# Local attention with a token shift: where the shifted, turned rows are written

## The edit

ScalarE's evacuation now writes `uT` already shifted, in two instructions of 64 partitions, before each site (`tr_act`, n 0 and 1) and in `x_out` of the first layer. VectorE zeroes the first column of each sequence once per site. The `hT` buffers, the copies, their semaphore and GpSimd's clearing of the buffers are gone; TensorE's projections read `uT`, in layer 1 after a wait for ScalarE.

```diff
@@ setup2_pool
-            zeros = [hT[n][:, :] for n in range(2)]
-            for z in zeros:
-                pool.memset(z, 0.0)
@@ tr_dve
+            if n in SHIFTED:
+                dve.memset(uT[64:128, :].rearrange("p (b k) -> p b k", k=SEQ)[:, :, 0:1], 0.0)
@@ tr_act
+        SHIFTED = (0, 1)
+
+        def turned_out(act, dst, src, shifted):
+
+            if not shifted:
+                return act.activation(dst, src, ACT.Copy)
+            to, fr = (v[64:128, :].rearrange("p (b k) -> p b k", k=SEQ) for v in (dst, src))
+            act.activation(dst[0:64, :], src[0:64, :], ACT.Copy)
+            return act.activation(to[:, :, 1:SEQ], fr[:, :, 0:SEQ - 1], ACT.Copy)
+
-                act.activation(uT[:, c * CH:(c + 1) * CH], B[c][:, :], ACT.Copy).then_inc(s.uT_ready, 1)
+                turned_out(act, uT[:, c * CH:(c + 1) * CH], B[c][:, :], n in SHIFTED).then_inc(s.uT_ready, 1)
@@ lo_pe
             def hT_of(q):
-                return hT[(q // 2) % 2][:, (q % 2) * P:(q % 2 + 1) * P]
+                return uT[:, q * P:(q + 1) * P]
             def k_proj(q):
                 n = tb + q
-                pe.wait_ge(s.hT_ready, hb + q // 2 + 1)
+                if l:
+                    pe.wait_ge(s.xT_done, hb - NBATCH + q // 2 + 1)
@@ lo_dve
-            def shifted(b):
-                src = uT[:, b * SEQ:(b + 1) * SEQ]
-                h = hT[b % 2]
-                if l:
-                    dve.wait_ge(s.xT_done, hb - NBATCH + b + 1)
-                if b > 1:
-                    dve.wait_ge(s.v_ps, tb + 2 * b - 2)
-                    dve.wait_ge(s.q_ps, tb + 2 * b - 2)
-                dve.tensor_copy(h[0:64, :], src[0:64, :])
-                dve.tensor_copy(h[64:128, 1:SEQ], src[64:128, 0:SEQ - 1]).then_inc(s.hT_ready, 1)
@@ lo_dve step
-                if has(2) and q % 2 == 0:
-                    shifted((q + 2) // 2)
@@ ff_act x_out
-                act.activation(uT[:, b * SEQ:(b + 1) * SEQ], MX[:, 0:SEQ], ACT.Copy).then_inc(s.xT_done, 1)
+                turned_out(act, uT[:, b * SEQ:(b + 1) * SEQ], MX[:, 0:SEQ], not l).then_inc(s.xT_done, 1)
@@ site_dve
-            lo1.shifted(0)
```

More of the change, by code:

```diff
@@ L45 @@
 inv_b u_stored inv_ps st_y2 st_y3 ld_x consts wt_ready ld_first ld_vec ld_late ld_w1 vec_ps ph_pe ph_act
-ph_dve ph_pool x_new stats_raw stats_ready rs_var rs_ready ln_done ln_ps hT_ready q_ps k_ps v_ps vx1 sqk_done
+ph_dve ph_pool x_new stats_raw stats_ready rs_var rs_ready ln_done ln_ps q_ps k_ps v_ps vx1 sqk_done
 rq_ab rk_ab qr_ready kadd_ready vx0 ssk_raw ss_ready rn_ready rn_self kr_ready qT_ps qT_ready kT_ps kT_ready
@@ L192, in build @@
         stg_flat = stg[:, :, :].rearrange("p t d -> p (t d)")
-        hT = [sb(f"hT{n}", [P, SEQ]) for n in range(2)]
         kT = [cut(n * 1024, 4, SEQ) for n in range(2)]
@@ L577, in build @@
         LoPe = namedtuple("LoPe", "step k_proj q_proj q_turn k_turn")
-        LoDve = namedtuple("LoDve", "step shifted rope squares")
+        LoDve = namedtuple("LoDve", "step rope squares")
         LoAct = namedtuple("LoAct", "step square qk_out")
@@ L809, in step @@
                     maxima(q)
-            return LoDve(step, shifted, rope, squares)
+            return LoDve(step, rope, squares)
         def lo_act(act, l, pb):
```

## What the kernel has to compute

```python
def shift_token(t):
    t1, t2 = jnp.split(t, 2, axis=-1)
    t2 = jnp.pad(t2, ((0, 0), (1, 0), (0, 0)))[:, :-1]
    return jnp.concatenate([t1, t2], axis=-1)

def _layer(x, wqkv, qs, ksc, wo, lg, lb, w1, b1, w2, b2):
    h = shift_token(x)
    q, k, v = jnp.split(h @ wqkv, 3, axis=-1)
    ...   # 8 heads of 64: l2norm, scales, rotary, windows of 64 keys and the 64 before them
    x = x + o @ wo
    h = shift_token(x)
    ...   # layernorm, GEGLU, x = x + h @ w2 + b2
```

## Where the time went without the edit

| what | value |
| --- | --- |
| median of 3 runs | 1526.61 us (1523.53 to 1527.84) |
| the profiled execution: its own time, its span | 1514.81 us, 1513.0 us |
| mean granted clock of TensorE in it | 0.921 |
| busy over the span: PE, DVE, ACT, POOL | 1221.5, 1029.3, 838.4, 810.2 us |
| `hT` copies, L747 (x32): shortest, median, longest | 273, 858, 1306 ns |
| `hT` copies, L748 (x32): shortest, median, longest | 291, 1261, 1311 ns |
| 30 to 190 us, attention of site 0, layer 0 | DVE busy 134.75, PE 140.05, ACT 119.04, POOL 116.21 us; clock 0.95 |
| 245 to 400 us, attention of site 0, layer 1 | DVE busy 130.42, PE 134.33, ACT 122.56, POOL 113.26 us; clock 0.98 |
| 650 to 820 us, attention of site 1, layer 0 | DVE busy 137.76, PE 145.18, ACT 127.69, POOL 118.49 us; clock 0.93 |
| 870 to 1030 us, attention of site 1, layer 1 | DVE busy 134.51, PE 140.77, ACT 125.63, POOL 110.95 us; clock 0.98 |

### Profiler output for the unedited kernel

One profiled execution on the slowest core, in us unless ns is written; L12 is line 12 of the kernel. 1 busy time (PEld: TensorE's weight loads), 2 busy tenths in 40 slices (PEclk: granted clock), 3 DMA queues, 4 the chain that ended last, 5 costly groups with the idle time before them and its releaser, 6 DMA issues. The chain is left out here.

```text
span 1513.0 us, 36644 instructions
## 1 busy us (share of the span) xinstructions
PE 1221.5 (81%) x12613; PEld 901.2 (60%) x12614; DVE 1029.3 (68%) x2606; ACT 838.4 (55%) x2434; POOL 810.2 (54%) x862
## 2 busy tenths in 40 slices
PE   3888988889888899769898889889699916477983
PEld 1556675666665555436666756668399804347983
DVE  4888857999675566569995699968734346675434
ACT  1677855888634444448886478874345511132552
POOL 2867726877455334067773577744257720014773
PEclk9999999999999999979999999999799957877997
DMA  6001100011100000000111000112267520004674
GB/s 199 9 19 22 23 18 10 16 23 22 29 11 2 3 3 3 2 1 16 23 23 29 11 15 22 23 25 68 56 188 222 172 61 0 0 29 146 205 208 138
DMA packets 69840, 79.22 MB, mean 52 GB/s; under 512 B 26598, under 2 KB 49829, under 8 KB 69541
## 3 DMA queue, kind: packets, MB, share of 16 engines
q1 hardware_dynamic: 64037, 65.49, 15.5%
q0 software_dynamic: 5632, 11.55, 2.9%
HBM read 55.52 MB, written 8.91 MB: 43 GB/s over the span
## 5 line engine op out<-in xcount | busy, mean ns | idle before, releaser
L922 POOL TENSOR_TENSOR rnp<-ss,mhalf 128x16 f32<-128x16 f32 x64 | 186.7, 2918 | 85.9 <-DVE ss L770 85.4
L1996 DVE SCALAR_TENSOR_TENSOR act_b<-bank,vec,gl 128x128 f32<-128x128 f32 x264 | 76.7, 345 | 144.7 <-ACT gl L1819 110.7
L1743 PE MATMUL bank<-arena 128*128 128x128 f32 x1056 | 138.8, 283 | 2.9 <-DVE act_b L1996 1.4
L1743 PEld LDWEIGHTS bank<-arena 128*128 128x128 f32 x1056 | 130.0, 198 | 9.6 <-issue 4.0
L2038 POOL DMA_INDIRECT arena<-u_rows,inv_u x88 | 86.8, 986 | 87.9 <-DVE inv_u L1967 41.8
L854 ACT ACTIVATE pA<-bank,nb,rn 128x128 f32<-128x128 f32 x256 | 113.2, 465 | 5.7 <-DVE nb L781 5.7
L854 ACT ACTIVATE pB<-bank,nb,rn 128x128 f32<-128x128 f32 x256 | 113.2, 462 | 5.3 <-DVE nb L781 4.6
L1819 ACT ACTIVATE gl<-bank,vec 128x128 f32<-128x128 f32 x264 | 77.8, 365 | 68.5 <-PE bank L1743 63.8
L821 ACT ACTIVATE arena<-bank 128x512 f32<-128x512 f32 x128 | 77.0, 603 | 69.4 <-DVE ss L765 53.5
L597 PE MATMUL bank<-arena,hT 128*128 128x512 f32 x128 | 76.6, 683 | 48.0 <-DVE hT L748 47.1
L1543 DVE TENSOR_REDUCE act_b<-bank 128x2 f32<-128x512 f32 x128 | 79.5, 684 | 46.6 <-PE bank L1432 46.6
(11 more groups left out here) (327 smaller groups left out, 3329.3 us busy)
## 6 DMA issues: line engine op xcount, KB each, us to landing
arena<-in_L_ffn_We SPq DMA_DIRECT2D x88, 384.0 KB
arena<-arena SPq DMA_DIRECT2D x64, 128.0 KB, 2.3
arena<-in_L_ffn_We SPq DMA_DIRECT2D x3, 768.0 KB, 7.3
arena<-U SPq DMA_DIRECT2D x32, 64.0 KB
u_rows<-U SPq DMA_DIRECT2D x2, 1024.0 KB, 5.2
U<-y_rows SPq DMA_DIRECT2D x4, 512.0 KB, 5.4
uT<-y_rows SPq DMA_DIRECT2D x4, 512.0 KB, 6.2
arena<-U SPq DMA_DIRECT2D x32, 63.5 KB
```

Source lines behind the costliest of these rows:

```text
L922: pool.tensor_tensor(rnp[:, :], ss[:, 1, :], mhalf[:, :], ALU.pow).then_inc(s.rn_self, 1)
L1743: m = pe.matmul(bank[q % 2][:, j * P:(j + 1) * P], we1[q][:, half * HR + j * P:half * HR + (j + 1) * P], xT[:, q, :], start=True, stop=True)
```

## Forecast, written ahead of the run

VectorE was taken to set the pace in the attention stages. Two stages of each layer give 70 us, less 6 us for ScalarE's split evacuations: 1526.6 - 64 = 1463 us, range 1437 to 1494 us.

## Measured

Change in run time: -4.2%.

| what | before | after |
| --- | --- | --- |
| median, timed beside each other | 1529.3 us (1523.53 to 1533.2, 8 runs) | 1465.39 us (1463.64 to 1466.84, 8 runs) |
| ratio, 95% interval | | 0.9581 [0.9565, 0.9597], faster |
| the profiled execution, its span | 1514.81 us, 1513.0 us | 1464.52 us, 1462.7 us |
| busy PE, DVE, ACT, POOL | 1221.5, 1029.3, 838.4, 810.2 us | 1209.1, 986.9, 847.8, 822.8 us |

What follows compares the result with a forecast made beforehand.

Steps and rivals of the forecast that it cites:

- the mechanism: Attention stages: about 2.8 us a pair of steps, 0.65 waiting and 2.12 copies, leave VectorE's order ahead of the probabilities.
- The rival by which the time would rise to 1532 us: Copies only filled time, TensorE's clock falls as it grows busier, split evacuations lengthen other stages: 1532 us; chance of slower 0.02.
- The floor of a step: Attention stages: ScalarE needs 8.4 us between exponentials of successive steps, so two steps stay at or above 16.8 us.
- What comes back: Scaling of the probabilities on VectorE stretches from 0.69 to 1.48 us, so about 0.8 us of the gain returns.
- Layer 0 against layer 1: Attention stages: gain of 2.8 us a pair in layer 0, where TensorE's late start delays the maxima, 1.6 us in layer 1.
- The number of pairs: Attention stages: a 160 us stage of layer 0 is about 20 us a pair; 22 us a stage there, 13 in layer 1.
- ScalarE's split evacuations: They add perhaps 0.6 us in eight places and 0.4 us in sixteen, mostly hidden behind TensorE; charged 6 us.

## Looking back

### Why the prediction was right, and where its terms were off

**The main cause.** VectorE's copies of the shifted rows stood in its order ahead of the scaling of the probabilities, and VectorE's order is what the attention stages go by. With the copies alone put back into the new kernel, unread and unawaited, it took 1493.3 us instead of 1465.4, so 28 of the 64 us are VectorE's time. The rest is the handing over that came with them: with VectorE's wait for TensorE's projections put back as well, 1505.6 us; with TensorE's wait for the copies too, 1521.8 us, which can't be told from the kernel before beside it (ratio 0.9983 [0.9947, 1.0019]). So nothing of the gain has to be sought in the layout or in ScalarE; the interval leaves at most 8 us for them. The traces agree: from the first scaling of a stage to that of its last step, added up over the four attention stages, they show 489.6 us after, 520.6 with the copies, 530.3 with VectorE's wait as well, 538.3 with both waits and 542.0 before.

**The time.** 1463 us was forecast, 1465.4 measured: right, and the mechanism, copies and a wait in VectorE's order ahead of the scaling, is the one that the runs showed. That the number came within 3 us is in part luck: several terms of the sum were off and made up for each other. It gave 22 us to each stage of layer 0 and 13 us to each of layer 1, 70 us in all, less 6 for ScalarE; between the two profiled executions the stages shrank by 17.3, 11.9, 12.7 and 10.5 us, 52 us in all. The medians lie 64 us apart because the profiled execution of before was one of its faster ones. The rival by which the time would rise to 1532 us needed TensorE's clock to fall as it grows busier; its mean was 0.921 before and 0.922 after.

**The floor of a step.** The forecast put two steps at 16.8 us, from the 8.4 us between ScalarE's exponentials in one step, and at 17.2 us in layer 0; most pairs in all four stages take 16.56 us. It is less ScalarE's own time, since ScalarE too waits 0.4 to 0.5 us in such a step, than a ring: in the trace of after, VectorE's maxima end, four exponentials run, VectorE waits 0.2 to 0.4 us for the last of them, scales, and goes through the rest of its order to the next maxima.

**What comes back.** It was forecast that the scaling, which took 0.69 us behind the copies, would take 1.48 us without them; it does, in nearly every step in the middle of the stages. The reason can be read in the times of GpSimd's sums around it, in the trace of after:

```profile
287.73 1.27 POOL L906 TENSOR_TENSOR arena<-arena 128x512 f32<-128x512 f32 x1
288.95 1.73 POOL L913 TENSOR_TENSOR arena<-arena 128x512 f32<-128x512 f32 x1
```

The scaling starts at 288.07 inside the first sum, and the second sum, which starts inside the scaling, takes 1.73 us, where in the kernel before it took 1.31 us ahead of the second copy. The Trainium skill, SBUF — State Buffer, section "Who interferes with whom", says that a VectorE instruction with two SBUF inputs and a GpSimd instruction that reads SBUF exclude each other, and the one that issues later stands still until the other has ended. The trace agrees: the scaling has two SBUF inputs and loses about 0.8 us, and the next sum loses about 0.4.

**Layer 0 against layer 1.** The forecast charged 2.8 us a pair in layer 0 and 1.6 us in layer 1, by the layer. This step was wrong in its reason: it is not the layer by itself. It set a slow projection of layer 0 beside a copy of layer 1, behind which the projection ran at full clock, and it divided a stage of 160 us, the filling and emptying of the pipeline included, by eight. In the profile of before three of the four stages, of both layers, hold pairs of 18.35 us as well as pairs of 20.1 us; the gain is 1.8 us on one and 3.6 us on the other. In each of the seven long pairs TensorE's granted clock fell to half behind a wait of 1.85 to 2.17 us for the copies, at the restart or within about 1.2 us of it (granted clock 0.57 in the 4 us after one such wait, two projections in 3.7 us instead of 2.0). Six of the seven stand in layer 0, so the layer may bear on how often it happens; no run tells. The Trainium skill, TensorE: Matmul & The Clock Gate, section "What's actually happening", names the two levels and says that the low one is the default which activity lifts; the trace shows both levels, and shows waits of 2.17 us that ended at either. The wait alone costs nothing: in the profiled execution with the copies and both waits put back, the three stages that stayed at full clock took 132.3 to 132.6 us from first to last scaling, where with VectorE's wait alone the stages took 132.3 to 133.3 us; the stage with the long steps took 141.1 us.

**The number of pairs.** The forecast counted eight pairs a stage, each at the full gain. In the profile of before only five a stage give it, and the step with the first copy behind the start of the pipeline gives 1.3 us more; the last steps have no copy. By the short pairs this is 4 x (5 x 1.8 + 1.3) = 41 us, and the run with the copies and VectorE's wait put back, whose pairs are all short, stands 40 us above the kernel after. The other 24 us of the 64 are put down to TensorE's wait for the copies, by way of the half clock, which the forecast had not priced by itself: it had charged a slow first projection to layer 0. Of them 16 us were measured by putting that wait back; the other 8 lie between that run's median and the kernel before's, which was 1525.3 us in one set of runs and 1529.3 us in another, and no run accounts for them by themselves.

**ScalarE's split evacuations.** 6 us were charged. With the evacuations unsplit (and the shift left out) the kernel took 1464.3 us, about 1 us less, within the interval: the charge was too high. The profile after shows the room: until TensorE has turned the rows, ScalarE sits idle for 20.5 us ahead of the split evacuations of `tr_act` and 10.7 us ahead of those of `x_out`.

**The spread of before.** The kernel before spread over 1515.4 to 1535.2 us in eleven runs, and the new kernel with the whole old order put back over 1512.7 to 1530.6 us in ten; with VectorE's wait but TensorE awaiting no copy the spread was 1504.5 to 1507.0 us. The likely reason is that the number of falls to half clock changes from one execution to the next: the profiled execution with the old order put back had five long steps of 9.17 to 9.45 us, each about 1.7 us or more above 7.49. TensorE's mean granted clock, noted for each of these executions, agrees: with the old order put back it was 0.923 in the fastest execution and 0.910 in the slowest, and in thirteen executions of the kernel before beside it 0.917 in the fastest (1517.7 us) and 0.906 in the slowest (1534.6 us), while it stayed between 0.918 and 0.926 in all runs in which TensorE awaited no copy. The long steps themselves were seen in one execution of each kernel only, and what decides between half and full clock after a wait of the same length stays open.

### What to carry to other kernels

A small operation on the engine whose order paces a loop can cost most of its length, and the waits that stand before it, whatever its share of the busy time (here copies of 1.8 us lengthened a pair of steps by 1.25 us); look for an engine that already touches the same data, here ScalarE's evacuation, which could write it shifted for about 1 us in all. A buffer that is handed round in a ring (one engine waits for the readers, then the readers wait for it) can cost far more than its two waits apart: 0.9 us for one, 12.3 us for the other, 28.5 us for both, each on top of the copies; without the copies, both waits together cost nothing that could be measured (1467.0 against 1465.4 us). When steps of one loop show two lengths, compare the granted clock in them before explaining the difference by the stage.

### What the runs showed of the hardware

- TensorE's granted clock fell to half after some waits of 1.85 to 2.18 us in a stream that was otherwise busy, at the restart or within about 1.3 us of it, and not after others: after 2.17 us the two instructions of a projection took 2.07 us in the kernel before and, after the same 2.17 us, 1.12 us in the old order put back. After waits of 0.90 and 1.37 us, again and again in the runs that had only these, the steps kept the length that they have at full clock.
- The same VectorE copy of 64x256 took 0.37 us where it started just ahead of GpSimd's sum and 0.86 or 1.02 us in the kernel before, where it started inside one; the scaling took 0.69, 1.05 or 1.48 us, by when it started against those sums. A delay can so shorten the instruction behind it.
